# Two conditional residual layers on one core: bias tables moved to SyncE's load queue, and a new order of TensorE's first instructions

## The chip, the cores and the metric

The kernel runs on one core of one Trainium2 chip. The metric is the device time of one execution in microseconds; a profiled execution also has a span, from its first to its last instruction on the engines, which is a little shorter than its time.

## The reference

Everything is float32. `x` is 32 sequences of 64 tokens with 256 features. Each sequence has two ids: one picks a weight and a bias out of 64 (first layer), the other out of 8 (second layer).

```python
W = L0_weight[category_ids]            # 64 tables of 256 x 256
x = x + einsum('bli,bio->blo', x, W) + L0_bias[category_ids][:, None, :]
W = L1_weight[subject_id]              # 8 tables of 256 x 256, stored as (out, in)
x = x + einsum('bnh,boh->bno', x, W) + L1_bias[subject_id][:, None, :]
```

## The kernel before

The work goes by pairs of sequences: two sequences of 64 tokens fill the 128 partitions, so there are 16 pairs, loaded two at a time ("duos", 256 KB of x each).

SyncE issues every large load, in an order written by hand (lines 161 to 180): x of the first duo (`load_x`, L135), the first two of four loads of the second layer's weights W1 (`load_w1`, L141, 512 KB each, two tables a load), then it waits for the category ids, reads eight of them into registers (L144), and loads the two first-layer weights of pair 0 (`load_w0`, L152, 256 KB each), the rest of W1, pair 1's W0, x of the second duo, and so on. The four small loads go through ScalarE's queue (L235 to L238): category ids, subject ids, and the two bias tables, 64 x 256 and 8 x 256, which lie one under the other in `tables`.

TensorE's order is written by hand too (L453 to L509). It begins with `keep_warm` (L449 to L451): products of a zeroed tile, called dummies here, whose results nobody reads. Then two small products spread the ids over partitions (L457, L458); VectorE compares them with a row index and so gets the one-hot table `hot` (L338). `transpose_x(0)` (L383) turns x of the first duo, three more dummies follow, then the transposes of W1's first two tables (`transpose_w1`, L394; eight for two tables), another dummy, and the product of the one-hot table with the bias tables (L469 and L472), which waits for both bias loads and for `hot`. ScalarE and VectorE copy the transposes of W1 out of PSUM; ScalarE also cuts the gathered bias into three bfloat16 parts, with two small products between the cuts (L446).

After that come pair 0's first product (`multiply_w0`, L407), W1's tables 4 to 7, pair 1's first product, and then the steady run: per duo the transposes of x and of the first layer's result, first products (L407) and second ones (`multiply_w1`, L432 for the bias and L438). VectorE adds the residuals (L292, L313), and SyncE stores the results. A copy of the picked W1 table goes into a ring ahead of every second product (L230 on ScalarE, L284 on VectorE for the first two pairs).

Of the kernel before, what the change touches and what calls it, by code (L numbers as in the profile page):

```python
# [16 lines left out]
WARM_UP = 16  # L17
# [4 lines left out]
def two_conditional_layers(nc, x, cat, sub, w0, b0, w1, b1, out):  # L22
# [10 lines left out]
    C, S = w0.shape[0], w1.shape[0]  # L33
# [4 lines left out]
    TABLE = C + S  # L38
# [8 lines left out]
    with ExitStack() as ctx:  # L47
        def sbuf(name, shape, dtype=F32):
            return ctx.enter_context(nc.sbuf_tensor(name, shape, dtype))
# [4 lines left out]
        def sem(name):  # L54
            return ctx.enter_context(nc.semaphore(name))
# [7 lines left out]
        tables = sbuf("tables", [TABLE, D])  # L63
# [29 lines left out]
        b0_loaded = sem("b0_loaded")  # L93
        b1_loaded = sem("b1_loaded")
# [8 lines left out]
        identity_ready = sem("identity_ready")  # L103
# [28 lines left out]
        @block.sync  # L132
        def _(sp):
            def load_x(j):
                sp.dma_start(x_all[:, 2 * j:2 * j + 2, :],  # L135
                             x_pairs[2 * j:2 * j + 2].rearrange("j p d -> p j d")
                             ).then_inc(x_loaded[j], 16)

            def load_w1(i):
                group = slice(i * W1_LOAD, (i + 1) * W1_LOAD)  # L140
                sp.dma_start(w1_nat[:, group], w1_rows[:, group]).then_inc(w1_loaded[i], 16)  # L141

            def categories(quad):
                _, cats = nc.values_load_multi_w_load_instructions(  # L144
                    cat_row[0:1, 8 * quad:8 * quad + 8], engines=[SP_ENGINE],
                    min_val=0, max_val=C - 1, skip_runtime_bounds_check_because=IDS_IN_RANGE)
                return cats

            def load_w0(pair, cats):
                for h in range(2):  # L150
                    b = 2 * pair + h
                    sp.dma_start(w0_all[:, b],  # L152
                                 w0_rows[bass.ds(cats[b % 8], 1)].rearrange("c p k o -> (c p) k o")
                                 ).then_inc(w0_loaded[pair], 16)

            def store(first, last):
                sp.wait_ge(out_ready, last)
                sp.dma_start(out_pairs[first:last].rearrange("j p d -> p j d"),
                             out_all[:, first:last, :]).then_inc(out_stored, 16)

            load_x(0)
            for i in range(4 // W1_LOAD):
                load_w1(i)
            sp.wait_ge(cat_loaded, 16)
            cats = categories(0)
            load_w0(0, cats)
            for i in range(4 // W1_LOAD, S // W1_LOAD):
                load_w1(i)
            load_w0(1, cats)
            load_x(1)  # L170
            load_w0(2, cats)
            load_x(2)
            load_w0(3, cats)
            load_x(3)
            for quad in range(1, 4):
                cats = categories(quad)
                for pair in range(4 * quad, 4 * quad + 4):
                    load_w0(pair, cats)
                    if pair % 2 and pair // 2 + 2 < DUOS:
                        load_x(pair // 2 + 2)  # L180
            for j in range(DUOS - 1):
                store(2 * j, 2 * j + 2)
            store(PAIRS - 2, PAIRS - 1)
            store(PAIRS - 1, PAIRS)
            sp.wait_ge(out_stored, 16 * (DUOS + 1))
# [14 lines left out]
        def _(act):  # L200
# [33 lines left out]

            act.dma_start(cat_row[:, :], cat.rearrange("(a b) -> a b", a=1)).then_inc(cat_loaded, 16)  # L235
            act.dma_start(sub_row[:, :], sub.rearrange("(a b) -> a b", a=1)).then_inc(sub_loaded, 16)
            act.dma_start(tables[0:C, :], b0).then_inc(b0_loaded, 16)
            act.dma_start(tables[C:TABLE, :], b1).then_inc(b1_loaded, 16)  # L238
            act.wait_ge(warm_zeroed, 1)
            nc.scalar.activation(warm_act[:, :], warm[:, 0:1], COPY)  # L240
            act.wait_ge(sub_loaded, 16)
# [133 lines left out]
        def _(pe):  # L375
            def transpose_x(j):
                pe.wait_ge(x_loaded[j], 16)
                if j:
                    pe.wait_ge(xT_ready, j)
                for k in range(K):  # L380
                    for u in range(2):
                        col = (2 * k + u) * P
                        last = nc.tensor.transpose(ps_xT[:, col:col + P], x_all[:, 2 * j + u, k:D:K],  # L383
                                                   identity[:, :])
                last.then_inc(xT_filled, 1)
# [63 lines left out]
            def keep_warm(n):  # L449
                for _ in range(n):  # L450
                    nc.tensor.matmul(ps_prod1[3][:, 0:D], warm[:, 0:P], warm[:, :], start=True, stop=True)  # L451

            pe.wait_ge(warm_zeroed, 1)  # L453
            keep_warm(WARM_UP - 4)
            pe.wait_ge(ones_ready, 1)
            pe.wait_ge(ids_floated, 2)
            nc.tensor.matmul(ps_ids[0:C, :], ones_row[:, :], ids_float[:, 0, :], start=True, stop=True)  # L457
            nc.tensor.matmul(ps_ids[C:TABLE, :], ones_row[:, 0:S], ids_float[:, 1, :],  # L458
                             start=True, stop=True).then_inc(ids_spread, 1)
            pe.wait_ge(identity_ready, 1)  # L460
            transpose_x(0)
            keep_warm(3)
            for s in range(2):
                transpose_w1(s)
            keep_warm(1)
# [64 lines left out]
```

## Time and profile before

| | us |
|---|---|
| runs of the kernel | 55.58, 55.94, 60.34 (median 55.94) |
| the profiled execution | 55.67 |
| its span | 53.9 |
| TensorE's products, busy in the span | 49.8 (92%) |

The profile numbers its times from the span's start. PE is TensorE's products, PEld its weight loads (which overlap them), DVE VectorE, ACT ScalarE; SPq and ACTq are the instruction queues of SyncE and ScalarE, in which a load's row is the time that its issue took, not its transfer. A float32 product counts as two instructions in the chain and in some counts. The ends of products are modelled, so consecutive rows of PE may overlap a little.

### The profile page before, as it was taken

The numbers are of one execution on the slowest core, as the hardware profiler recorded it, in microseconds if no ns is written. First come the engines' busy times: TensorE is split into PE (matmuls) and PEld (weight loads), VectorE is DVE, ScalarE is ACT, GpSimd is POOL, SyncE is SP. The second block draws the span as 40 slices with busy tenths as digits, with TensorE's granted clock in tenths as the row PEclk, the third lists the DMA queues.
The fourth block names the chain that finished last, engine by engine and source line by source line (L and its number), as shares of the span: only waits on it lengthen the run. The fifth ranks groups of instructions, "written<-read, shape, count | busy, mean of one in ns | idle before, by whom it ended". The sixth has DMA issues, their size and how long they took to land.

```text
span 53.9 us, 1198 instructions
## 1 busy us (share of the span) xinstructions
PE 49.8 (92%) x412; PEld 34.0 (63%) x412; DVE 24.7 (46%) x62; ACT 26.0 (48%) x47; POOL 1.0 (2%) x8
## 2 busy tenths in 40 slices
PE   2999999997999999999999999999999999999900
PEld 1758978595657667666665867666576666656400
DVE  2442051649805355445443734455364346646330
ACT  0091445474489965635937490765449188000000
POOL 4200000000000000000000000000000000000000
PEclk9999999999999999999999999999999999999999
DMA  0498999999999999999999999999916001400342
GB/s 0 108 365 291 320 359 365 401 390 375 370 376 373 382 379 365 388 369 386 377 375 384 371 376 387 385 386 376 366 68 212 0 0 49 145 0 0 120 172 97
DMA packets 10170, 14.83 MB, mean 275 GB/s; under 512 B 876, under 2 KB 5044, under 8 KB 10164
## 3 DMA queue, kind: packets, MB, share of 16 engines
q1 hardware_dynamic: 10064, 14.68, 76.7%
q10 hardware_dynamic: 100, 0.07, 0.5%
q8 instruction: 3, 0.05, 0.4%
q14 instruction: 3, 0.02, 0.1%
HBM read 12.66 MB, written 2.10 MB: 274 GB/s over the span
## 4 chain that ended last, share of the span: by engine, by line
PE 71%; DMA 13%; SPq 9%; issue 2%; DVE 1%
PE ps_prod L407 26%; PE ps_prod L438 26%; DMA w_all<-in_L_cond_weight 13%; PE ps_x1T L417 8%; PE ps_xT L383 7%; PE ps_prod L432 4%; SPq L141 3%; SPq L152 3%; SPq L144 2%; SPq L135 1%; DVE out_all L313 1%
## 5 line engine op out<-in xcount | busy, mean ns | idle before, releaser
L230 ACT ACTIVATE w_ring<-w_T 128x512 f32 x30 | 17.0, 622 | 7.3 <-PE ps_prod L438 6.6
L407 PE MATMUL ps_prod<-w_all,xT_ring 128*64 128x256 f32 x128 | 15.8, 386 | 0.4 <-DMA w_all<-in_L_cond_weight 0.4
L438 PE MATMUL ps_prod<-w_ring,x1T_ring 128*64 128x256 f32 x128 | 16.1, 378 | 0.0
L407 PEld LDWEIGHTS ps_prod<-w_all,xT_ring 128*64 128x64 f32 x128 | 8.5, 136 | 4.9 <-issue 0.9
L438 PEld LDWEIGHTS ps_prod<-w_ring,x1T_ring 128*64 128x64 f32 x128 | 8.6, 136 | 3.7
L292 DVE TENSOR_TENSOR x_ring<-ps_prod,x_all 128x256 f32<-128x256 f32 x16 | 6.8, 424 | 8.6 <-PE ps_prod L407 8.6
L313 DVE TENSOR_TENSOR out_all<-ps_prod,x_ring 128x256 f32<-128x256 f32 x16 | 6.8, 424 | 8.1 <-PE ps_prod L438 8.1
L203 ACT ACTIVATE xT_ring<-ps_xT 128x512 f32<-128x512 f32 x8 | 4.8, 597 | 6.1 <-PE ps_xT L383 6.1
L383 PE MATMUL ps_xT<-identity,x_all 128*128 128x128 f32 x32 | 5.7, 304 | 0.0
L417 PE MATMUL ps_x1T<-identity,x_ring 128*128 128x128 f32 x32 | 5.4, 287 | 0.0
L305 DVE TENSOR_TENSOR x1T_ring<-ps_x1T,b_cols 128x512 f32<-128x512 f32 x7 | 4.8, 693 | 1.1 <-PE ps_x1T L417 0.8
L417 PEld LDWEIGHTS ps_x1T<-identity,x_ring 128*128 128x128 f32 x32 | 3.4, 140 | 3.1 <-issue 2.3
L383 PEld LDWEIGHTS ps_xT<-identity,x_all 128*128 128x128 f32 x32 | 4.6, 206 | 0.5 <-DMA x_all<-in_x 0.4
L451 PE MATMUL ps_prod<-warm 128*128 128x256 bf16 x16 | 3.9, 409 | 1.1 <-DVE warm L316 1.1
L272 DVE COPY w_T<-ps_prod 128x512 f32<-128x512 f32 x4 | 2.8, 692 | 4.1 <-PE ps_prod L394 4.1
L394 PE MATMUL ps_prod<-identity,w_nat 128*128 128x128 f32 x32 | 4.6, 293 | 0.0
L432 PE MATMUL ps_prod<-bias_parts,batch_hot 96*64 96x256 bf16 x32 | 4.5, 277 | 0.0
L394 PEld LDWEIGHTS ps_prod<-identity,w_nat 128*128 128x128 f32 x32 | 4.1, 156 | 0.1
L451 PEld LDWEIGHTS ps_prod<-warm 128*128 128x128 bf16 x16 | 2.2, 142 | 1.8 <-DVE warm L316 1.1
L208 ACT ACTIVATE w_T<-ps_prod 128x512 f32<-128x512 f32 x4 | 2.5, 632 | 1.6 <-PE ps_prod L394 1.5
L432 PEld LDWEIGHTS ps_prod<-bias_parts,batch_hot 96*64 96x64 bf16 x32 | 1.8, 109 | 1.4 <-issue 0.2
L240 ACT ACT_TABLE_LOAD x1 | 1.3, 1283 | 2.7 <-issue 2.7
(34 smaller groups left out, 10.4 us busy)
## 6 DMA issues: line engine op xcount, KB each, us to landing
w_all<-in_L_cond_weight SPq DMA_DIRECT2D x32, 256.0 KB, 8.4
x_all<-in_x SPq DMA_DIRECT2D x8, 256.0 KB, 8.6
w_nat<-in_L_cond_weight SPq DMA_DIRECT2D x4, 512.0 KB, 5.9
out<-out_all SPq DMA_DIRECT2D x7, 256.0 KB, 6.2
out<-out_all SPq DMA_DIRECT2D x2, 128.0 KB, 1.7
tables<-in_L_cond_bias ACTq DMA_DIRECT2D x1, 64.0 KB, 4.7
cat_row<-in_itok_B ACTq DMA_DIRECT2D x1, 0.1 KB
sub_row<-in_itok_B ACTq DMA_DIRECT2D x1, 0.1 KB
```

What stands on the lines that cost most here:

```text
L203: nc.scalar.activation(xT_ring[:, j % 2].rearrange("p k u t -> p (k u t)"), ps_xT[:, :], COPY).then_inc(xT_ready, 1)
L230: last = nc.scalar.activation(w1_ring[:, b % 8].rearrange("p k o -> p (k o)"), w1_T[:, bass.ds(subs[b % 8], 1)].rearrange("p a k o -> p (a ...
L292: nc.vector.tensor_tensor(x1_ring[:, pair % 4, :], ps_prod0[pair % 2][:, 0:D], x_all[:, pair, :], ALU.add).then_inc(x1_ready, 1)
L305: nc.vector.tensor_tensor(x1T_ring[:, j % 2].rearrange("p k u (h l) -> p k (u h) l", h=2), ps_x1T[:, :].rearrange("p (k b l) -> p k b l", ...
L313: nc.vector.tensor_tensor(out_all[:, pair, :], ps_prod1[pair % 4][:, 0:D], x1_ring[:, pair % 4, :], ALU.add).then_inc(out_ready, 1)
L383: last = nc.tensor.transpose(ps_xT[:, col:col + P], x_all[:, 2 * j + u, k:D:K], identity[:, :])
L394: last = nc.tensor.transpose(ps_prod1[s % 4][:, col:col + P], w1_nat[:, s, m, kh * P:(kh + 1) * P], identity[:, :])
L407: last = nc.tensor.matmul(ps_prod0[pair % 2][half, 0:D], xT_ring[:, j % 2, k, u, half], w0_all[:, 2 * pair + h, k, :], start=(k == 0), sto ...
L417: last = nc.tensor.transpose(ps_x1T[:, col:col + P], x1_ring[:, pair % 4, k * P:(k + 1) * P], identity[:, :])
L432: nc.tensor.matmul(ps_prod1[pair % 4][half, 0:D], batch_hot[:, b:b + 1].to_broadcast([PARTS * B, L]), bias_parts[:, :], start=True, stop=F ...
L438: last = nc.tensor.matmul(ps_prod1[pair % 4][half, 0:D], x1T_ring[:, j % 2, k, u, half], w1_ring[:, (2 * pair + h) % 8, k, :], start=False ...
L451: nc.tensor.matmul(ps_prod1[3][:, 0:D], warm[:, 0:P], warm[:, :], start=True, stop=True)
```

## The change

Three edits. The two loads of bias tables go from ScalarE's queue to SyncE's, behind the first two W1 loads and in front of the wait for the category ids. TensorE begins with 16 dummies in place of 12, with x's transposes right behind them and two more dummies behind these. The two products that spread the ids come after that, and two dummies stand behind them where three stood behind x's transposes.

```diff
@@ sync @@
             load_x(0)
             for i in range(4 // W1_LOAD):
                 load_w1(i)
+            sp.dma_start(tables[0:C, :], b0).then_inc(b0_loaded, 16)
+            sp.dma_start(tables[C:TABLE, :], b1).then_inc(b1_loaded, 16)
             sp.wait_ge(cat_loaded, 16)
             cats = categories(0)
             load_w0(0, cats)
@@ scalar @@
             act.dma_start(sub_row[:, :], sub.rearrange("(a b) -> a b", a=1)).then_inc(sub_loaded, 16)
-            act.dma_start(tables[0:C, :], b0).then_inc(b0_loaded, 16)
-            act.dma_start(tables[C:TABLE, :], b1).then_inc(b1_loaded, 16)
@@ tensor @@
             pe.wait_ge(warm_zeroed, 1)
-            keep_warm(WARM_UP - 4)
+            keep_warm(WARM_UP)
+            pe.wait_ge(identity_ready, 1)
+            transpose_x(0)
+            keep_warm(2)
             pe.wait_ge(ones_ready, 1)
             pe.wait_ge(ids_floated, 2)
             nc.tensor.matmul(ps_ids[0:C, :], ones_row[:, :], ids_float[:, 0, :], start=True, stop=True)
             nc.tensor.matmul(ps_ids[C:TABLE, :], ones_row[:, 0:S], ids_float[:, 1, :],
                              start=True, stop=True).then_inc(ids_spread, 1)
-            pe.wait_ge(identity_ready, 1)
-            transpose_x(0)
-            keep_warm(3)
+            keep_warm(2)
             for s in range(2):
                 transpose_w1(s)
```

On TensorE, at the start of the program, as a difference of the two kernels (`warm` is the dummies' tile, `ids_float` the ids, `ps_xT` the transposes of x, `w_nat` W1 as loaded; the changed kernel's lines lie one to three further down):

```order
-L451 MATMUL ps_prod<-warm 128x256 x12
-L457 MATMUL ps_prod<-ids_float,ones_row 64x32
-L458 MATMUL ps_prod<-ids_float,ones_row 8x32
+L451 MATMUL ps_prod<-warm 128x256 x16
 L383 MATMUL ps_xT<-identity,x_all 128x128 x4
-L451 MATMUL ps_prod<-warm 128x256 x3
+L451 MATMUL ps_prod<-warm 128x256 x2
+L460 MATMUL ps_prod<-ids_float,ones_row 64x32
+L461 MATMUL ps_prod<-ids_float,ones_row 8x32
+L451 MATMUL ps_prod<-warm 128x256 x2
 L394 MATMUL ps_prod<-identity,w_nat 128x128 x8
```

The ids' two products have moved behind x's transposes, and there are 20 dummies in front of W1's transposes where there were 15.

On SyncE, at the start of its program (the row of `cat_row` is the read of ids into registers, behind the wait for them):

```order
 L135 DMA x_all<-in_x 128x2x256
 L141 DMA w_nat<-in_L_cond_weight 128x2x512 x2
+L164 DMA tables<-in_L_cond_bias 64x256
+L165 DMA tables<-in_L_cond_bias 8x256
 L144 TENSOR_LOAD cat_row
 L152 ISA
```

Two issues now stand between W1's first loads and the read of the ids; everything that SyncE issues later comes behind them.

## Rows read from the trace of the kernel before

**Rows 1.** The page's head: span and instructions.

```profile
span 53.9 us, 1198 instructions
```

**Rows 2.** The chain that ended last, in order of time: start us, us, what.

```profile
0.75 0.44 SPq L135
...
6.07 6.96 DMA w_all<-in_L_cond_weight
...
13.16 1.08 PE ps_prod L407 x8
...
50.40 0.89 PE ps_prod L438 x8
```

**Rows 3.** Timeline, TensorE to 13.2 us: start, us, engine, line, what, count [idle before].

```profile
1.06 2.74 PE L451 MATMUL ps_prod<-warm 128*128 128x256 bf16 x12 [1.06 <-DVE warm L316]
...
3.73 0.42 PE L457 MATMUL ps_prod<-ids_float,ones_row 1*64 1x32 f32 x2
...
4.28 1.13 PE L383 MATMUL ps_xT<-identity,x_all 128*128 128x128 f32 x4
...
5.21 0.84 PE L451 MATMUL ps_prod<-warm 128*128 128x256 bf16 x3
...
5.85 1.48 PE L394 MATMUL ps_prod<-identity,w_nat 128*128 128x128 f32 x8
...
7.28 0.60 PE L469 MATMUL ps_prod<-tables,hot 72*96 72x256 f32 x2
...
8.36 1.09 PE L394 MATMUL ps_prod<-identity,w_nat 128*128 128x128 f32 x8
...
13.13 0.66 PEld L407 LDWEIGHTS ps_prod<-w_all,xT_ring 128*64 128x64 f32 x8 [0.59 <-issue]
13.16 1.08 PE L407 MATMUL ps_prod<-w_all,xT_ring 128*64 128x256 f32 x8 [0.38 <-DMA w_all<-in_L_cond_weight]
```

**Rows 4.** Tile ps_prod to 8 us: min/median/max ns, first and last start us.

```profile
L394 PE MATMUL ps_prod<-identity,w_nat x8: 272/352/417, 5.8 to 7.1; 128*128 128x128 f32 x8
```

**Rows 5.** Timeline, VectorE: the comparison that makes the one-hot table.

```profile
4.46 0.31 DVE L338 TENSOR_SCALAR hot<-ps_prod,row_index 72x96 f32<-72x96 f32 x1 [0.40 <-PE ps_prod L458]
```

**Rows 6.** Timeline, the issues of SyncE and ScalarE.

```profile
1.25 0.97 SPq L141 DMA_DIRECT2D w_nat<-in_L_cond_weight  x2
1.32 0.23 ACTq L236 DMA_DIRECT2D sub_row<-in_itok_B  x1
...
1.59 0.60 ACTq L237 DMA_DIRECT2D tables<-in_L_cond_bias  x1
...
2.23 0.48 ACTq L238 DMA_DIRECT2D tables<-in_L_cond_bias  x1
...
3.43 0.90 SPq L152 DMA_DIRECT2D w_all<-in_L_cond_weight  x2
```

**Rows 7.** Tiles w_nat, tables, w_all: issues begun by 4 us, each with its landing below.

```profile
L141 SPq DMA_DIRECT2D w_nat<-in_L_cond_weight x2: 458/460/462, 1.3 to 1.8; - x2
...
DMA to landing us min/median/max: 3.9/4.8/5.8
...
L237 ACTq DMA_DIRECT2D tables<-in_L_cond_bias x1: 600/600/600, 1.6 to 1.6; - x1
...
DMA to landing us min/median/max: 4.7/4.7/4.7
...
L152 SPq DMA_DIRECT2D w_all<-in_L_cond_weight x2: 356/358/360, 3.4 to 4.0; - x2
...
DMA to landing us min/median/max: 4.6/4.8/5.0
```

**Rows 8.** Stretches: us, then busy us (count) by engine, PEclk, DMA share, GB/s.

```profile
1.50:2.00 0.50, 0.50 (x4) 0.38 (x3) 0.44 (x2) 0.00 (x0) 0.24 (x2) 1.00 0.10 29
2.00:4.40 2.40, 2.40 (x14) 1.45 (x13) 0.77 (x5) 1.49 (x2) 0.00 (x0) 1.00 0.93 316
4.40:6.60 2.20, 2.20 (x11) 2.00 (x12) 0.31 (x1) 0.60 (x1) 0.00 (x0) 1.00 0.94 292
...
8.40:13.00 4.60, 4.39 (x37) 3.42 (x36) 2.54 (x6) 2.95 (x6) 0.00 (x0) 1.00 1.05 389
```

## What was predicted

> **What bounds the kernel now.** I read the page's head first, then the chain of waits, then the timeline of the start, because the change touches nothing behind it. The profiled execution took 55.67 us; its span is 53.9 us [rows 1], so 1.77 us lie around the span. The chain [rows 2] has three parts. First SyncE issues loads from 0.75 us on. Then one transfer, the second half of pair 1's W0 (issued at 6.07 us), lands 6.96 us later at 13.03 us. Then TensorE runs from 13.16 us to 51.29 us (50.40 + 0.89) without a wait in the chain, and one VectorE addition and the last store end it. So a change ahead of 13.16 us moves the end by exactly what it moves that start, and nothing else of it counts. The start is the later of two things: the landing of that W0, and TensorE being done with the last W1 transposes. The timeline shows that the landing is the later one by little: TensorE sat idle for 0.38 us in front of the product, its weight loader for 0.59 us [rows 3].
>
> That makes the three parts of the start worth the following. SyncE's issue is ahead of the landing by almost 7 us: the queue is full. TensorE has 0.38 us to spare (by the modelled ends) or 0.59 us (by the loader). I use the smaller.
>
> The clock has to be read from durations, since the granted clock reads 1.00 in every stretch. W1's first eight transposes, which begin between 5.8 and 7.1 us, last between 417 and 272 ns with 352 in the middle, so about half of them at each level, 1.2 and 2.4 GHz [rows 4]; four at 0.23 us apart from 5.85 us put the rise at about 6.8 us. Before it rose the engine had run dummies from 1.06 us, the ids' products, x's transposes, three dummies and half of the first eight W1 transposes [rows 3].
>
> **The change part by part.**
>
> *TensorE's row.* One half-clock dummy takes (2.74 - 0.42) / 11 = 0.211 us in the row of 12, where 0.42 us is the length of one (the three later ones last 0.84 = 0.42 + 2 x 0.21) [rows 3]. The four transposes of x take 5.21 - 4.28 = 0.93 us at half clock, the ids' products 4.28 - 3.73 = 0.55 us. Eight W1 transposes at full clock take 8 x (1.09 - 0.27) / 7 = 0.94 us. With the clock rising where it rose before, the new order runs:
> - 16 dummies from 1.06 us: to 4.44 us. x has landed by then, since its transposes began at 4.28 us before.
> - x's transposes to 5.37, two dummies to 5.79, the ids to 6.34, two dummies to 6.76 us.
> - W1's first eight transposes, now wholly at full clock, to 7.70 us; one dummy at full clock, half of 0.211 us: 7.81 us.
>
> There the bias product starts; before, it started at 7.28 us [rows 3]. So TensorE is 0.53 us late: five dummies more (12 + 3 against 16 + 2 + 2) cost 1.06 us at half clock, less 0.14 us for the hole between the first dummies and the ids (3.59 to 3.73), less 0.38 us because W1's first transposes and the dummy behind them now run wholly at full clock (1.05 us against 7.28 - 5.85 = 1.43). If the clock rises earlier, at 4.4 us say, the row is done by about 6.9 us. The comparison on VectorE that the bias product also needs began 0.73 us after the ids' products (4.46 against 3.73), took 0.31 us, and would end near 6.8 us [rows 3, 5]: hidden behind W1's transposes in either case.
>
> *Bias tables.* ScalarE issued them at 1.59 and 2.23 us; the larger one landed 4.7 us after its issue, at 6.3 us, while SyncE's second W1 load, issued at about 1.8 us, took 5.8 us, to 7.6 us [rows 6, 7]. SyncE's loads land in the order of their issue here (W1's first at 3.9 us after 1.25 us, then the second, then pair 0's W0 at 3.43 + 4.6 = 8.03 us). So the tables, now behind both W1 loads and in front of W0, should land between 7.6 and 8.0 us. I take 7.6 us, the end nearest to W1's row, because their 72 KB moved among W1's bytes before and now moves behind them: the sum of both is the same. At 7.6 us they are hidden by TensorE's own 7.81 us. At 8.0 us the bias product is 0.72 us late.
>
> The Trainium skill ("DMA: Bandwidth & Descriptors", Queues, rings and completion order) says that each DMA engine goes round its queues by packets, so a short transfer on a queue of its own goes in between a long one's packets, and one on the same queue starts behind it. The landing of 6.3 us ahead of W1's 7.6 us agrees with it. By it the move alone delays the tables by over a microsecond; the rule speaks against this part of the change.
>
> *SyncE's queue.* Two more issues stand in front of W0. SyncE's own W1 issues took 0.97 / 2 = 0.49 us each; the bounds are ScalarE's 0.23 us for sub_row and 0.60 + 0.48 us for the tables themselves [rows 6]. So 0.46 to 1.08 us; I take 1.0 us, near the rows of the same size. Every later load is issued 1.0 us later: the first W0 at 4.4 instead of 3.43 us, pair 1's second half at 7.1 instead of 6.07 us. What hides this is the queue. In front of the first W0 stand 256 + 2 x 512 + 72 KB, 1.38 MB. By 4.40 us 0.5 x 29 + 2.4 x 316 = 773 KB had moved, by 6.60 us 2.2 x 292 = 642 KB more, 1.42 MB [rows 8]. So the queue holds work until about 6.5 us. The first load's bytes were hardly moving before 2.0 us though it was issued at 0.75 us; with 1.25 us of delay the first W0 has bytes ready at 5.7 us, 0.8 us before the queue would be empty. Then the landing at 13.03 us stays, since the same bytes stand ahead of it. If that cover were gone, all of the 1.0 us would come: pair 1's W0 at 14.0 us, 0.87 us behind 13.16.
>
> *ScalarE* loses two issues (1.08 us) and loads its function table earlier; its first real work waits for x's transposes, so I cost it at nothing. Those end near 5.6 us, as before (4.28 + 1.13 = 5.41).
>
> **Sum.** TensorE is 0.53 us late at the bias product and I see no wait behind it that would take this up before the start at 13.16 us, so it is 0.53 us late at W1's end; 0.38 us of that is covered by the wait for W0. The start moves by 0.15 us: 55.67 + 0.15 = 55.8 us. With the loader's 0.59 us as the cover it is 55.67 us; with the tables at 8.0 us it is 55.67 + 0.72 - 0.38 = 56.0 us. The profiled execution is 0.27 us below the median of the runs shown (55.94), and 0.09 above the lowest. About 2% (1.1 us) is what a measurement of this kernel can tell from no change.
>
> **Rivals.**
>
> 1. *Both sides of the start come earlier* (faster). Between 4.40 and 6.60 us the queue moved 292 GB/s against 389 later [rows 8]; (389 - 292) x 2.2 = 213 KB, 0.55 us at the later rate. This is the stretch in which the tables of the other queue lay among W1's packets. If the tables were the reason and the new order has no such hole, W0 lands near 12.5 us. TensorE must then also be early, which needs the clock up by 5 us. The start is then bound by TensorE at its old 12.78 us: 55.67 - 0.38 = 55.3 us. Against it: 72 KB is little for such a hole.
>
> 2. *SyncE starves the queue* (slower). The mechanism of the 1.0 us above; it decides once W0's first bytes are ready later than 6.5 us. For it: the queue already runs below its rate from 4.40 us. Against: 0.8 us to spare. Price 0.3 to 0.87 us, up to 56.5 us.
>
> 3. *The clock rises late* (slower, beyond 2%). If the clock stays low past W1's first transposes, 16 of them cost 16 x (0.232 - 0.117) = 1.8 us more (0.93 / 4 = 0.232 each), the bias products about 0.7 us more: 0.53 + 2.5 - 0.38 = 2.6 us, 58.3 us; it decides where the low clock still stands at 7.8 us. Against it: the row of after has fewer holes than that of before, and there the clock rose in the midst of transposes [rows 4].
> The Trainium skill ("TensorE: Matmul & The Clock Gate", Part 4: PE-mode transpose) says that transposes do not count as busy in the way products do and that the full clock does not engage for them. By that rule x's transposes inside the row would be a break in it and W1's would run slow to their end; rows 4 show W1's transposes going from 417 to 272 ns on their way, so the trace does not bear the rule out here.
>
> 4. *The row changes nothing of the clock, or changes it for nothing.* If the clock rises earlier, TensorE only waits longer: for the tables (7.6 us, 0.32 us behind 7.28, within the 0.38 us) and then for W0. 55.67 us, no change.
>
> **How the numbers follow.** Forecast (late by 0.0 to 0.35 us, 55.7 to 56.0): 0.57. Rival 4 (55.6 to 55.7): 0.15. Rival 1 (55.2 to 55.5): 0.11. Rival 2 (56.0 to 56.6): 0.11. Rival 3 (57 to 58.3): 0.06. The range from 55.2 to 56.8 leaves out rival 3 and a little of the spread of the measurement at either end. Faster by over 2% (under 54.6 us) would need a start before 12.1 us, which no case gives: 0.03 for what I do not see. Slower by over 2%: rival 3 and the worst end of rival 2: 0.07. Within: 0.90.
>
> **What would show it.** In the profile of the changed kernel: the bias product near 7.8 us and the tables' landing near 7.6 us; the first W0 issued near 4.4 us, with no fall of the moved bytes around 5.5 to 6.5 us; the product of pair 1's W0 starting at 13.1 to 13.4 us with TensorE's wait for it gone or nearly; from there to TensorE's end the same 38.1 us. I am wrong if this stretch changes length, if W0 of pair 1 lands away from 13.0 us by over 0.3 us, or if W1's first transposes run at 417 ns throughout.

## The result, and the profile after

The changed kernel took 56.91 us in the median (56.02 to 57.72, 26 runs), the kernel before in the same rounds 55.90 us. The ratio of the two is 1.0125, with a 95% interval from 1.009 to 1.016: some 0.7 us slower by the ratio and 1.0 us by the medians, where 0.15 us were forecast; the median lies 0.1 us beyond the top of the range. (A ratio here is formed from the runs within 1.5% of the fastest of their kernel, which for the changed kernel is about half of them, so it can differ from the quotient of the medians.) The profiled execution took 56.56 us, with a span of 54.8; before, 55.67 and 53.9.

The chain of waits of the changed kernel, in order of time (start us, us, what):

```profile
4.39 0.39 SPq L152
...
7.02 6.83 DMA w_all<-in_L_cond_weight
13.84 0.14 issue
13.98 1.08 PE ps_prod L407 x8
...
51.30 0.89 PE ps_prod L438 x8
```

It has the same links as [rows 2]. From the start of pair 1's product to TensorE's end it is 38.2 us (51.30 + 0.89 - 13.98), as before. So nearly all of the loss is in front of the product: it starts at 13.98 us, 0.82 us later than in [rows 2], and the transfer that releases it lands at 13.84 us instead of 13.03.

Was TensorE late? Its timeline to 14 us, the rows that answer to [rows 3]:

```profile
1.06 3.60 PE L451 MATMUL ps_prod<-warm 128*128 128x256 bf16 x16 [1.06 <-DVE warm L316]
4.45 1.06 PE L383 MATMUL ps_xT<-identity,x_all 128*128 128x128 f32 x4
5.31 0.63 PE L451 MATMUL ps_prod<-warm 128*128 128x256 bf16 x2
5.87 0.38 PE L460 MATMUL ps_prod<-ids_float,ones_row 1*64 1x32 f32 x2
...
6.56 1.04 PE L394 MATMUL ps_prod<-identity,w_nat 128*128 128x128 f32 x8
7.43 0.27 PE L451 MATMUL ps_prod<-warm 128*128 128x256 bf16 x1
...
7.80 0.64 PE L470 MATMUL ps_prod<-tables,hot 72*96 72x256 f32 x2
...
13.98 1.08 PE L407 MATMUL ps_prod<-w_all,xT_ring 128*64 128x256 f32 x8 [0.37 <-DMA w_all<-in_L_cond_weight]
```

Up to 7.80 us the row runs as forecast, a little better: the eight transposes of W1 from 6.56 us take 1.04 us, which is full clock throughout ([rows 4] has half of them at 417 ns). TensorE was done with its dummy by about 7.54 us and waited for the bias tables until 7.80. Its wait in front of pair 1's product is 0.37 us, as long as before (0.38): it was late by 0.52 us at the bias product, and yet it waited. The W0 of pair 1 had become later still.

SyncE's queue shows when the loads were issued; compare [rows 6]:

```profile
2.27 0.56 SPq L164 DMA_DIRECT2D tables<-in_L_cond_bias  x1
2.87 0.52 SPq L165 DMA_DIRECT2D tables<-in_L_cond_bias  x1
...
4.39 0.92 SPq L152 DMA_DIRECT2D w_all<-in_L_cond_weight  x2
5.36 0.94 SPq L141 DMA_DIRECT2D w_nat<-in_L_cond_weight  x2
6.48 0.89 SPq L152 DMA_DIRECT2D w_all<-in_L_cond_weight  x2
7.42 0.85 SPq L135 DMA_DIRECT2D x_all<-in_x  x1
```

The first W0 is issued at 4.39 us (forecast 4.4). The tile view of the two halves of pair 0's W0, issued at 4.39 and 4.97 us:

```profile
L152 SPq DMA_DIRECT2D w_all<-in_L_cond_weight x1: 393/393/393, 4.4 to 4.4; - x1
...
DMA to landing us min/median/max: 3.6/3.6/3.6
```

```profile
L152 SPq DMA_DIRECT2D w_all<-in_L_cond_weight x1: 343/343/343, 5.0 to 5.0; - x1
...
DMA to landing us min/median/max: 4.4/4.4/4.4
```

By this view the first half landed at 7.99 us; before, it landed at 8.03 [rows 7]. The second, and TensorE needs both, landed at 9.37 us where [rows 7] have 3.97 + 5.0 = 8.97: 0.4 us late. So the cover that I counted held for the first half alone. In the second profile of the changed kernel (below) both halves had landed by 8.6 us and pair 1's W0 was later still, so there the loss lies wholly behind pair 0's W0. The stretches of the changed kernel (us, busy us by engine, PEclk, DMA share, GB/s):

```profile
1.50:2.00 0.50, 0.50 (x4) 0.38 (x3) 0.48 (x3) 0.45 (x1) 0.24 (x2) 1.00 0.16 49
2.00:4.40 2.40, 2.40 (x13) 1.73 (x12) 0.73 (x5) 1.04 (x2) 0.00 (x0) 1.00 1.11 331
4.40:6.60 2.20, 2.20 (x15) 1.62 (x14) 0.09 (x1) 0.60 (x1) 0.00 (x0) 1.00 0.95 318
6.60:9.60 3.00, 2.91 (x23) 2.26 (x21) 1.14 (x3) 1.00 (x2) 0.00 (x0) 1.00 1.02 263
9.60:13.00 3.40, 3.37 (x28) 2.42 (x27) 1.81 (x4) 1.95 (x4) 0.00 (x0) 1.00 1.02 379
```

And those of the kernel before, cut in the same places:

```profile
6.60:9.60 3.00, 3.00 (x24) 2.40 (x24) 1.03 (x3) 1.55 (x3) 0.00 (x0) 1.00 1.02 363
9.60:13.00 3.40, 3.19 (x27) 2.40 (x27) 2.21 (x5) 2.02 (x5) 0.00 (x0) 1.00 1.05 388
```

From 6.6 to 9.6 us the loads moved 263 GB/s where they moved 363 before: (363 - 263) x 3.0 = 300 KB less. Up to 6.6 us the changed kernel had been ahead by 103 KB (0.5 x 20 + 2.4 x 15 + 2.2 x 26), and behind 9.6 us it lost another 3.4 x 9 = 31 KB. That leaves 228 KB by 13.0 us, 0.60 us at 379 GB/s, of the 0.81 us by which W0 landed later. For the rest one has to look at how a load lands: in 16 counts, which the kernel waits for and whose times the trace holds, so in 32 for the two halves of a pair's W0. Pair 1's came in from 11.92 to 13.84 us with the middle at 12.77; before, from 11.39 to 13.03 with the middle at 12.25. The middle is 0.52 us later and the last 0.81 us: the parts of a load have also drifted apart, and the product waits for the last.

The DMA share is the same as before, 1.02. It is an average that can exceed 1 (1.11 from 2.0 to 4.4 us), so it does not by itself rule out that one engine or another stood empty. The packets' records, which have the start and the length of each, tell more. From 7.2 to 9.6 us 16.3 packets of 1 KB or more were under way on average and never fewer than 14, much as before (16.2); the core has 16 DMA engines. But 5.1 of them were packets that took over 0.3 us, where before it was 0.9. So in this execution the queue had not run dry; packets took longer.

### The profile page after: what moved, and what is told of

Its sections match the earlier page's. It is cut to its first block, busy times and chain, and to the rows that moved or that the text cites. A ratio compares the mean times of both kernels' runs of the same rounds, so it can differ in the third digit from the quotient of the medians.

```text
span 54.8 us, 1208 instructions
## 1 busy us (share of the span) xinstructions
PE 50.6 (92%) x417; PEld 34.4 (63%) x417; DVE 24.7 (45%) x62; ACT 26.0 (47%) x47; POOL 1.0 (2%) x8
## 4 chain that ended last, share of the span: by engine, by line
PE 70%; DMA 12%; SPq 10%; issue 2%; DVE 1%
PE ps_prod L407 26%; PE ps_prod L438 25%; DMA w_all<-in_L_cond_weight 12%; PE ps_x1T L417 8%; PE ps_xT L383 6%; PE ps_prod L432 4%; SPq L141 3%; SPq L152 3%; SPq L144 1%; SPq L164 1%; SPq L165 1%; SPq L135 1%; DVE out_all L313 1%
## 5 line engine op out<-in xcount | busy, mean ns | idle before, releaser
L438 PE MATMUL ps_prod<-w_ring,x1T_ring 128*64 128x256 f32 x128 | 16.2, 378 | 0.0
L451 PE MATMUL ps_prod<-warm 128*128 128x256 bf16 x21 | 4.9, 399 | 1.1 <-DVE warm L316 1.1
L451 PEld LDWEIGHTS ps_prod<-warm 128*128 128x128 bf16 x21 | 2.8, 140 | 2.0 <-DVE warm L316 1.1
L394 PEld LDWEIGHTS ps_prod<-identity,w_nat 128*128 128x128 f32 x32 | 3.5, 141 | 0.3 <-DMA w_nat<-in_L_cond_weight 0.3
L219 ACT ACTIVATE bias_parts<-ps_prod 96x256 bf16<-96x256 f32 x3 | 1.1, 379 | 2.1 <-PE ps_x1T L473 1.2
(34 smaller groups left out, 10.5 us busy)
```

Of the source, the lines that this page charges most:

```text
L394: last = nc.tensor.transpose(ps_prod1[s % 4][:, col:col + P], w1_nat[:, s, m, kh * P:(kh + 1) * P], identity[:, :])
L438: last = nc.tensor.matmul(ps_prod1[pair % 4][half, 0:D], x1T_ring[:, j % 2, k, u, half], w1_ring[:, (2 * pair + h) % 8, k, :], start=False ...
```

## The experiments

The question was what makes this slow stretch, called the hole below. Theories: the delay of SyncE's issues by the two new ones; the tables' bytes among SyncE's; TensorE's new order. Each rival has runs in which it is alone.

### Each part alone

**Tables only.** The two loads on SyncE's queue, TensorE's order as before.

```diff
-            act.dma_start(tables[0:C, :], b0).then_inc(b0_loaded, 16)
-            act.dma_start(tables[C:TABLE, :], b1).then_inc(b1_loaded, 16)
+            sp.dma_start(tables[0:C, :], b0).then_inc(b0_loaded, 16)
+            sp.dma_start(tables[C:TABLE, :], b1).then_inc(b1_loaded, 16)
```

> The kernel before with the tables' two loads on SyncE alone; TensorE's order as before. If SyncE's queue is the whole cause (by later issue or by what lies in the ring): +0.6 to +0.8 us on the kernel before, as the full change, with pair 1's W0 landing near 13.8 us and TensorE waiting for it 0.5 us or more. If TensorE's order is the cause: within 0.2 us of the kernel before.

Measured: 56.76 us against 56.26 of the kernel before, ratio 1.010 (1.002 to 1.018). The profile has the hole (241 GB/s from 6.6 to 9.6 us). Its execution took 59.03 us, since there TensorE ran at the low clock until about 14 us; the granted clock reads 1.00 throughout, but the timeline shows it by the length of W1's transposes, where the last row is back at the short ones:

```profile
6.04 1.91 PE L394 MATMUL ps_prod<-identity,w_nat 128*128 128x128 f32 x8
...
10.39 1.97 PE L394 MATMUL ps_prod<-identity,w_nat 128*128 128x128 f32 x8
...
14.28 1.04 PE L394 MATMUL ps_prod<-identity,w_nat 128*128 128x128 f32 x8
```

**TensorE's order only.** The tables stay with ScalarE; the diff is the tensor part of the change alone.

> TensorE's new order alone; the tables stay on ScalarE's queue. If SyncE's queue is the whole cause: within 0.2 us of the kernel before, pair 1's W0 landing at 13.0 us, and the wait for it shortened from 0.38 us to under 0.1 us since TensorE comes 0.5 us later. If TensorE's order has a part: +0.3 us or more.

Measured: 56.18 us against 56.26, ratio 1.007 (1.0005 to 1.014). No hole (350 GB/s). The bias product begins at 7.50 us, W0 lands at 13.11 us, and TensorE's wait for it shrinks, as I had reckoned:

```profile
13.24 1.08 PE L407 MATMUL ps_prod<-w_all,xT_ring 128*64 128x256 f32 x8 [0.24 <-DMA w_all<-in_L_cond_weight]
```

So the new order alone leaves the start where it was, within 0.1 us, and the hole belongs to the tables' move. From the start of pair 1's product to TensorE's end it takes 38.3 us here, 0.2 us more than before, which with the 0.08 us makes up this execution's 55.96 against 55.67 us. Whether the two losses overlap or add up (0.7% and 1.0%, together 1.25%) their intervals do not settle.

**The delay without the move.** Nothing is moved; SyncE waits for ScalarE's load of the subject ids ahead of its read of the ids.

```diff
+            sp.wait_ge(sub_loaded, 16)
             sp.wait_ge(cat_loaded, 16)
```

> The kernel before with one more wait on SyncE, for the subject ids (landed at 3.2 to 3.4 us in both traces), ahead of the read of the category ids; the tables stay on ScalarE's queue. It puts the first W0's issue near 4.4 us as the change does, without a byte more in the queue. If the later issue is the cause: +0.6 to +0.8 us, pair 1's W0 landing near 13.8 us. If the tables in SyncE's ring are the cause: within 0.2 us of the kernel before, W0 landing near 13.0 us.

Measured: 57.28 us against 56.26, ratio 1.019 (1.010 to 1.028). The first W0 is issued at 4.55 us, the rate from 6.6 to 9.6 us is 259 GB/s, W0 of pair 1 lands at 14.64 us. With the order and the tables of the kernel before, the delay makes the hole by itself. Its loss is no smaller than the change's; whether it is larger the two intervals, which overlap, leave open.

**No tables at all.** `tables` is zeroed by VectorE and not loaded, so both biases are left out of the result.

> The kernel before without the loads of the bias tables: they are zeroed by VectorE, so both biases are left out of the result. If the tables' small packets make the holes in the queue's rate (292 GB/s from 4.4 to 6.6 us): that stretch above 350 GB/s, pair 1's W0 landing near 12.5 us, and the time down by up to 0.38 us. If not: the hole stays, W0 lands near 12.9 us (72 KB less), the time within 0.2 us.

Measured: 56.09 us, between 54.47 and 58.43, against 56.26; ratio 0.977 (0.968 to 0.986). The medians are only 0.3% apart and the ratio rests on three executions, so the size of the gain is not settled; I read the profile alone. From 4.4 to 6.6 us the rate stays at 298 GB/s, close to the 292 of [rows 8], so the tables did not cause that dip and rival 1's ground falls. W0 of pair 1 lands at 12.60 us, 0.43 earlier than before. The first W0 is issued at 3.19 us, 0.24 us earlier, because the read of the ids takes 0.73 us in place of 0.95; the 72 KB that are missing are 0.19 us at 388 GB/s. The two add up to the 0.43 us, and then nothing is left for a mixing of the queues. That an earlier issue brings the landing forward by as much is an assumption, though: with the tables by GpSimd, below, the first W0 goes out as early (3.21 us) and pair 1's lands late.

### How much delay, and whose

These runs have TensorE's new order, and the tables with ScalarE where nothing else is said.

**A delay of three lengths.** SyncE waits, ahead of the ids, for TensorE's 8th, 9th or 10th dummy; `keep_warm` lets that dummy raise a semaphore.

```diff
+            sp.wait_ge(dummy_done, 1)
             sp.wait_ge(cat_loaded, 16)
```

The 8th:

> TensorE's new order, tables on ScalarE's queue, and SyncE waits for the eighth dummy (about 2.95 us) before it reads the ids: every load behind that is issued about 0.55 us later, without another byte in SyncE's queue. If the later issue is the cause and its cost grows with the delay: +0.3 to +0.6 us on the kernel with the new order alone (56.18 us), pair 1's W0 landing near 13.4 us. If what lies in SyncE's ring is the cause: as that kernel, W0 landing near 13.1 us.

The 9th:

> TensorE's new order, tables on ScalarE's queue, SyncE waits for the ninth dummy (about 3.2 us), W0 issued near 4.1 us, 0.75 us late. Between the half wait (56.19 us) and the full one (57.19 us): if the cost grows evenly, 56.6 to 56.8 us; if there is a step, at one of the two ends.

The 10th:

> The same with a wait for the tenth dummy (about 3.4 us), so that the first W0 is issued at about 4.4 us as in the full change. If the later issue is the cause: the time of the full change, 56.6 to 57.3 us, pair 1's W0 landing near 13.8 us or later. If the ring is the cause: 56.0 to 56.4 us, as the kernel with the new order alone.

Measured: the first W0 is issued at 3.90, 4.11 and 4.33 us, and W0 of pair 1 lands at 12.8, 14.03 and 14.88 us. The times are 56.19 us against 55.68 (ratio 1.012, 1.008 to 1.016), 56.47 against 55.80 (1.008, 1.004 to 1.013) and 57.19 against 55.68 (1.027, 1.022 to 1.032). The stretch from 6.6 to 9.6 us, first with the 8th, then with the 10th dummy:

```profile
6.60:9.60 3.00, 3.00 (x25) 2.47 (x23) 1.05 (x3) 1.38 (x3) 0.00 (x0) 1.00 1.04 390
```

```profile
6.60:9.60 3.00, 3.00 (x23) 2.58 (x22) 1.23 (x3) 1.01 (x2) 0.00 (x0) 1.00 0.79 231
```

The price does not rise with the delay in proportion: half a microsecond costs nothing in the profile, nine tenths cost 1.8 us of landing. The profile of the 8th dummy's run is a lucky one, however: it took 55.59 us, the fastest of six timings, and the other five lie between 55.99 and 56.40, so that the kernel is 1.2% slower all the same. With the longest wait part of the DMA engines' time is unoccupied too (0.79).

**One table instead of two.** Only the 8-row table goes to SyncE's queue; 0.5 us of issue instead of 1.1.

```diff
-            act.dma_start(tables[C:TABLE, :], b1).then_inc(b1_loaded, 16)
+            sp.dma_start(tables[C:TABLE, :], b1).then_inc(b1_loaded, 16)
```

> TensorE's new order; of the two tables only the small one (8 rows, 8 KB) goes through SyncE, the large one stays on ScalarE's queue. SyncE loses about 0.55 us, as with the wait for the eighth dummy. If the delay has a step between 0.5 and 1.0 us: no hole, 56.0 to 56.4 us. If one table in SyncE's ring is enough to make the hole: 56.6 us or more, W0 landing at 13.6 us or later.

Measured: 56.29 us against 55.80, ratio 1.008 (1.004 to 1.011). First W0 at 3.89 us, no hole (376 GB/s), W0 of pair 1 at 13.18 us. It agrees with the 8th dummy's run.

**The tables by GpSimd.**

```diff
-            act.dma_start(tables[0:C, :], b0).then_inc(b0_loaded, 16)
-            act.dma_start(tables[C:TABLE, :], b1).then_inc(b1_loaded, 16)
+            pool.dma_start(tables[0:C, :], b0).then_inc(b0_loaded, 16)
+            pool.dma_start(tables[C:TABLE, :], b1).then_inc(b1_loaded, 16)
```

> TensorE's new order with the tables' two loads issued by GpSimd, so that neither SyncE's nor ScalarE's queue carries them. If the later issue is the cause, SyncE's issues stand as before and the time is at most that of the kernel with the new order alone (56.0 to 56.4 us). If the tables' packets disturb the queue from wherever they come, the same holes from 4.4 to 6.6 us stay; if ScalarE's issues held SyncE up, the ids are read faster (0.75 us in place of 0.95) and W0 lands 0.2 to 0.4 us earlier: 55.6 to 56.0 us.

Measured: 56.30 us against 55.68, ratio 1.010 (1.006 to 1.015). SyncE issues early (first W0 at 3.21 us) and there is no hole from 6.6 to 9.6 us (369 GB/s). TensorE waits 0.73 us for the tables, which land at 7.7 us. And W0 of pair 1 lands at 13.73 us, although it was issued earlier than before. So a late SyncE is not the only way to lose this time. The counts of the landings show where it went here: of the 16 of x's second duo, 14 had come in by 13.67 us (before, all 16 by 13.75), the last two at 14.35 and 14.48 us; and of the second W1 load's, two already trailed at 8.21 and 8.29 us behind 14 by 7.48. Two parts of each load are late, and the load with them. Why these two are I have not explained.

**The change once more**, unchanged, as a measure of how far two calls agree.

> The full change once more, as the measure for the three others on the same chip: 56.5 to 57.3 us, pair 1's W0 landing near 13.8 us, a hole in the queue's rate between 6.5 and 9.6 us.

Measured: 56.73 us against 55.80, ratio 1.012 (1.008 to 1.017); the hole again (264 GB/s), W0 of pair 1 at 14.24 us.

### Which load's delay counts

**The change, with the third W1 load ahead of the ids.**

```diff
             sp.dma_start(tables[C:TABLE, :], b1).then_inc(b1_loaded, 16)
+            load_w1(2)
             sp.wait_ge(cat_loaded, 16)
```

> The full change with the third W1 load issued ahead of the read of the ids: 512 KB more in the queue while SyncE waits and reads, the first W0 issued 0.45 us later still. If the queue runs short because too few bytes stand in it while SyncE pauses, the hole shrinks and pair 1's W0 lands near 13.0 to 13.3 us: 55.9 to 56.4 us. If the later issue of W0 costs whatever stands ahead of it: 57 us or more, W0 landing at 13.8 us or later.

Measured: 56.41 us against 55.68, ratio 1.015 (1.010 to 1.020). The first W0 is issued at 4.80 us, later than in the change, but the hole is gone (362 GB/s) and W0 of pair 1 lands at 13.0 us. The time is lost elsewhere: TensorE stands 1.12 us for the tables (landed at 7.63 us), so pair 1's product begins at 13.61 us.

**The tables behind the first W0**, so that pair 0's W0 is on time and the third W1 load is not.

```diff
             load_w0(0, cats)
+            sp.dma_start(tables[0:C, :], b0).then_inc(b0_loaded, 16)
+            sp.dma_start(tables[C:TABLE, :], b1).then_inc(b1_loaded, 16)
```

> The full change with the tables issued behind pair 0's W0 in place of ahead of the read: pair 0's W0 goes out at 3.4 us as before, the rest of W1 and pair 1's W0 1.1 us late as in the change. If the pause ahead of the first W0 makes the hole: none from 6.5 to 9.6 us, pair 1's W0 landing by 13.2 us; the bias tables land near 8.7 us and TensorE waits for them about 1 us, so 56.3 to 56.8 us for that reason alone. If any delay of 1 us on SyncE makes it: the hole is there and W0 lands at 13.8 us or later.

Measured: 59.12 us against 55.80. I had thought until then that it was the pause ahead of the first W0; that theory fell here. The first W0 is issued at 3.21 us and the hole is there (270 GB/s). The tables land only at 9.07 us, and TensorE stands 2.36 us without work. Its granted clock still reads 1.00 from 9.37 to 11.25 us and then falls to the lower level (0.51 below). That is most of the loss:

```profile
9.37 0.64 PE L470 MATMUL ps_prod<-tables,hot 72*96 72x256 f32 x2 [2.36 <-DMA tables<-in_L_cond_bias]
```

```profile
11.60:14.80 3.20, 3.20 (x15) 1.81 (x14) 1.11 (x2) 0.98 (x3) 0.00 (x0) 0.51 1.06 382
```

**Only what stands behind W1 late.** The tables with ScalarE; SyncE waits for the ids' products behind the last W1 load.

```diff
             for i in range(4 // W1_LOAD, S // W1_LOAD):
                 load_w1(i)
+            sp.wait_ge(ids_spread, 1)
             load_w0(1, cats)
```

> The new order of TensorE with the tables on ScalarE's queue; SyncE waits for the ids' products (about 6.3 us) between the last W1 load and pair 1's W0, so that all W1 loads and pair 0's W0 are issued on time and only pair 1's W0 and what follows come about 1 us late. Theory A (what counts is that the third W1 load is issued by about 4.9 us): no hole, 350 GB/s or more from 6.6 to 9.6 us, W0 of pair 1 landed by 13.3 us, 56.2 us and no more than 0.8% above the kernel before. Theory B (a delay of about 1 us anywhere in SyncE's row leaves the hole): under 300 GB/s somewhere between 6.6 and 10.6 us, W0 of pair 1 at 13.8 us or later, 56.8 us or more.

Measured: 56.11 us against 56.11, ratio 1.004 (0.9998 to 1.008). Pair 1's W0 is issued at 6.66 us in place of 5.50, and lands at 13.0 us all the same. No hole, and no wait in front of the product:

```profile
6.60:9.60 3.00, 3.00 (x23) 2.58 (x22) 1.23 (x3) 1.00 (x2) 0.00 (x0) 1.00 1.03 373
```

```profile
13.27 1.08 PE L408 MATMUL ps_prod<-w_all,xT_ring 128*64 128x256 f32 x8
```

**Only W1's second half and what follows late.** SyncE waits for x's transposes between pair 0's W0 and the third W1 load.

```diff
             load_w0(0, cats)
+            sp.wait_ge(xT_filled, 1)
             for i in range(4 // W1_LOAD, S // W1_LOAD):
```

> As the run with the wait behind W1, but SyncE waits for x's transposes (about 5.4 us) between pair 0's W0, which is issued on time at 3.4 us, and the third W1 load, which comes at about 5.5 us in place of 4.4. Theory A (the third W1 load's lateness makes the hole): 270 GB/s or less from 6.6 to 9.6 us, ten or more 2 KB packets of over 0.5 us, W0 of pair 1 at 13.8 us or later, 56.8 us or more. Theory C (the first W0's lateness, or the read of the ids behind the tables, makes it): 350 GB/s or more, W0 at 13.3 us or earlier, 56.2 us.

Measured: 56.15 us against 56.11, ratio 1.007 (1.002 to 1.012). The third W1 load is issued at 5.54 us. The profile lies between the two theories: half a hole, and W0 of pair 1 at 13.51 us. The timings do not tell this kernel from TensorE's order only (ratio 1.007 as well).

```profile
6.60:9.60 3.00, 3.00 (x26) 2.40 (x24) 0.98 (x4) 1.47 (x3) 0.00 (x0) 1.00 0.94 320
```

```profile
7.17 6.34 DMA w_all<-in_L_cond_weight
13.51 0.14 issue
```

### Attempts at a faster version

All four issue three W1 loads ahead of the read of the ids, with the tables on ScalarE's queue.

```diff
-            for i in range(4 // W1_LOAD):
+            for i in range(3):
                 load_w1(i)
...
-            for i in range(4 // W1_LOAD, S // W1_LOAD):
-                load_w1(i)
+            load_w1(3)
```

With TensorE's new order:

> TensorE's new order, tables on ScalarE's queue, the third W1 load ahead of the read. If the holes from 4.4 to 8.4 us in every kernel so far come of the short queue: all of them shrink, pair 1's W0 lands near 12.5 us, and TensorE, not W0, sets the start at 12.9 us: 55.3 to 55.8 us. If only the long pause makes a hole: 55.8 to 56.2 us, as with the new order alone.

With the order of the kernel before:

> The kernel before with only the third W1 load ahead of the read of the ids. If the short queue costs the kernel before something too: pair 1's W0 near 12.5 us, TensorE's start 12.8 us, 0.2 to 0.4 us under the kernel before. If not: within 0.1 us.

With the new order and 16 dummies ahead of W1's transposes in place of 20 (both pairs behind the first 16 left out):

> The kernel with the new order and the third W1 load ahead, without the two dummies behind x's transposes and the two behind the ids (16 + 1 are left). If TensorE's lateness sets the start once W0 comes early: 0.2 to 0.4 us under the kernel with all dummies. If W0 still sets it: the same time. If the four dummies raise the clock: 0.5 us over it or more, with W1's first transposes at 417 ns.

With the new order and the wait for the 10th dummy:

> The kernel with the full wait and TensorE's new order, but the third W1 load issued ahead of the wait and the read; W0's issue stays at about 4.33 us. If the cost of the wait is a queue with too few bytes in it: no hole from 7.2 to 10.4 us, pair 1's W0 landing by 13.3 us, 55.9 to 56.4 us against 57.19. If it is the late issue of W0 whatever is queued: W0 at 14 us or later, 56.9 us or more.

Measured, against 56.05 us: 57.03 (ratio 1.014, 1.008 to 1.019), 57.81 (1.022, 1.011 to 1.033), 57.97 (1.014, 1.002 to 1.026) and 58.57 us (1.021, 1.010 to 1.032). None gains. The late hole is gone or smaller (389, 391, 370 and 329 GB/s from 6.6 to 9.6 us), but an earlier one takes its place: 261, 194, 255 and 271 GB/s from 4.4 to 6.6 us. Pair 0's W0 now lands at 10.8 to 11.3 us, and in all but the third TensorE stands idle for it. In the third it is at the low clock instead: W1's first eight transposes take 1.97 us in place of 1.04, as they would if the four dummies left out were needed to raise the clock, and three of its six timings are over 58 us. In the fourth run:

```profile
11.08 1.69 PE L408 MATMUL ps_prod<-w_all,xT_ring 128*64 128x256 f32 x8 [1.55 <-DMA w_all<-in_L_cond_weight]
```

```profile
11.60:14.80 3.20, 3.20 (x16) 2.41 (x13) 0.42 (x1) 1.01 (x2) 0.00 (x0) 0.50 1.06 379
```

After 1.55 us without work the granted clock falls at about 11.4 us to 0.50, the lower level, for over 3 us; the eight products that follow take 1.69 us instead of 1.08.

### The runs side by side

One profile of each kernel; "long" counts SyncE's 2 KB packets under way between 6.5 and 10.5 us that took over 0.5 us (their median is 84 ns), with the longest. Sorted by the issue of the third W1 load.

| run | first W0 issued, us | third W1 issued, us | GB/s, 6.6 to 9.6 us | DMA share | long (longest, ns) | pair 1's W0 landed, us |
|---|---|---|---|---|---|---|
| third W1 ahead of the ids | 4.80 | 3.43 | 362 | 1.03 | 0 (289) | 13.0 |
| wait behind W1 | 3.41 | 4.36 | 373 | 1.03 | 0 (454) | 13.0 |
| TensorE's order only | 3.42 | 4.37 | 350 | 0.97 | 2 (540) | 13.11 |
| the kernel before | 3.43 | 4.38 | 363 | 1.02 | 4 (621) | 13.03 |
| 8th dummy | 3.90 | 4.84 | 390 | 1.04 | 0 (445) | 12.8 |
| one table | 3.89 | 4.85 | 376 | 1.03 | 2 (633) | 13.18 |
| 9th dummy | 4.11 | 5.06 | 335 | 1.02 | 7 (1284) | 14.03 |
| 10th dummy | 4.33 | 5.27 | 231 | 0.79 | 12 (1134) | 14.88 |
| tables behind W0 | 3.21 | 5.33 | 270 | 0.99 | 8 (1807) | 13.9 |
| the change | 4.39 | 5.36 | 263 | 1.02 | 11 (1609) | 13.84 |
| tables only (TensorE at the low clock) | 4.39 | 5.36 | 241 | 0.97 | 14 (1599) | 14.8 |
| the change again | 4.41 | 5.38 | 264 | 1.00 | 16 (978) | 14.24 |
| delay without the move | 4.55 | 5.50 | 259 | 0.86 | 7 (1260) | 14.64 |
| wait ahead of the third W1 | 3.41 | 5.54 | 320 | 0.94 | 0 (495) | 13.51 |

In these fourteen profiles the third W1 load parts the two groups: issued by 4.85 us, W0 of pair 1 lands by 13.2 us; issued at 5.06 us or later, it lands at 13.5 us or later. The first W0 does not part them: it may be issued at 4.80 us without harm and at 3.21 us with it. Nor does pair 1's own W0: 1.2 us later it lands in time (the wait behind W1). The last row says that W1's lateness alone makes only about 0.4 us (13.51 against 13.11), half of what the change loses. The rule is one of these fourteen and not of all: five profiles left out of the table have the third W1 load out early and pair 1's W0 late all the same. They are the four attempts (issued at 2.26 us, landed at 13.49 to 14.0 us), with their hole ahead of 6.6 us, and the tables by GpSimd (4.14 and 13.73 us), with no hole in either stretch (287 GB/s from 4.4 to 6.6 us, 292 before) but two late parts.

The packets under way from 7.2 to 9.6 us show that there are two kinds of hole. On average they were 15.2 to 16.5 in the first six profiles of the table, and so they were in the change's two (16.3 and 15.2), with the tables behind W0 (15.3) and with the 9th dummy (16.2), where it is mostly the slow packets that cost. But they fell to 11.4 with the 10th dummy, 12.5 with the delay without the move, 14.0 with the tables only and 14.4 with the wait ahead of the third W1. There part of the engines' time went empty.

Nor does an execution's time follow from its landing alone: with one table and with the wait behind W1, TensorE needs 38.8 and 38.7 us from pair 1's product to its end in place of 38.1, with a wait near 22.1 us in both.

## Why the prediction was wrong

**The step that failed** is the one on SyncE's queue, "What hides this is the queue", with its end "Then the landing at 13.03 us stays, since the same bytes stand ahead of it". I sized it at 0; it is 0.81 us. The delay itself came out as worked out: the first W0 issued at 4.39 us, forecast 4.4. The cover was counted for that first load, and there it held for one half: pair 0's W0 was complete 0.4 us late. I then took it for every load behind. Counted in the same way it would have held there too: in front of the third W1 load, issued at 5.36 us, stand 256 + 2 x 512 + 72 + 2 x 256 KB, 1.91 MB; by 6.6 us, when with 1.25 us of delay its first bytes are ready, 0.5 x 49 + 2.4 x 331 + 2.2 x 318 = 1.52 MB had moved. That leaves 0.39 MB in the queue, 1.0 us at 379 GB/s. Yet from there on the rate fell. Bytes in the queue were the wrong measure of cover.

**Rival 2** named the place, the delay of SyncE, and the price: 0.87 us at its upper end, up to 56.5 us. Its mechanism, W0's first bytes coming when the queue is empty, is not what the change's profile shows: the first half of W0 on time, DMA share 1.02, 16.3 packets under way. In the runs with the 10th dummy (share 0.79, 11.4 packets) and with the delay alone (0.86, 12.5) much of the loss is empty time, as rival 2 would have it, from about 7.2 us on. That the delay is the cause is shown, by the run that has it and nothing else of the change. That it acts mainly by way of the loads of W1's second half is not shown, only made likely: the three runs that moved one load at a time agree in direction, the last of them with half the size in its profile and nothing in its timings.

**TensorE's row** ended at 7.80 us for 7.81, but that it fits so well is luck. The clock rose about 0.5 us earlier than assumed (the two dummies from 6.33 us take 0.23 us in place of 0.42), and the engine was done at 7.54 us, as with the order alone, where the bias product begins at 7.50. What it had won it spent on waiting for the tables, forecast for 7.6 us: the larger one landed at 7.5 (2.27 + 5.2), the last count that the trace has of the smaller one came at 7.71, and the product followed 0.09 us behind. The new order alone moved pair 1's product by 0.08 us in its profile, forecast 0.15.

**Rival 1** has lost its ground: without the tables the dip from 4.4 to 6.6 us stays. **Rival 3** did not occur. **Rival 4** did, in TensorE's part, hidden behind the later W0. **The stretch behind the start** is 38.2 us, forecast 38.1.

On the issues the Trainium skill ("DMA: Bandwidth & Descriptors", Issuing engines are not separate DMA queues) says that sharing out DMAs over issuing engines saves only the sequencer's time, which is usually small relative to the transfer. Here that time was 0.56 + 0.52 us for 72 KB, and giving it back to one engine cost 0.8 us of the start: in this kernel the sequencer's time was the dear part.

What stays open: why packets take so long when SyncE's issues come 0.7 us late or more, and why the engines run partly empty in some of these kernels and not in others. The packets' records do not name their DMA engine, so whether it is always the same ones that run out of work could not be seen. That the parts of a load drift apart can: the 16 counts of x's second duo spread over 0.94 us in the kernel before and 0.84 to 1.25 us in the other five kernels of the table's upper part, but over 1.25 and 1.73 us in the two profiles of the change, 1.74 with the 9th dummy and 2.27 with the 10th. Each row of the table is one execution; how often a kernel meets the hole is not known.

## What to carry to other kernels

When issues are put in front of a row of loads, check the cover of each load behind them to its last part, not only the first bytes of the first: here the first half of W0 landed on time, and what was issued behind it paid. Try it by delaying single loads with a wait, which needs two lines; and set the profile's time beside the other timings before you read it, since one profile can be the luckiest execution of its kernel. Where the start is the later of two engines, time one part each.

## What the runs showed of the hardware that I had not expected

- A load lands with the last of its 16 counts. With two of them late by 0.7 us, in the run with the tables by GpSimd, W0 came 0.7 us late although the bytes moved at 369 GB/s.
- With SyncE about 1 us late, single 2 KB packets took up to 1.0 to 1.8 us (median 0.084; up to 0.62 before), and the load rate fell to 231 to 270 GB/s over 3 us, in the change's own profile with 16.3 packets under way, in the deepest hole with 11.4. SyncE's own issues slowed in the same stretch: the issue of x's second duo took 0.85 us at 7.42 us, and 0.56 us at 6.48 us in the kernel before.
- TensorE fell to the lower clock in the three profiles with an idle stretch of 1.55, 1.58 or 2.36 us, and stayed there for over 3 us (0.50 and 0.51 granted); behind the longest of them it fell only about 2 us after the engine had begun again. After 1.34 us, in the kernel before with three W1 loads ahead, it did not fall.
- The new order has a gain that the medians hide. In these rounds the kernel before took over 58 us in 15 of 129 timings, the changed kernel in none of 38 and TensorE's order only in none of 12. One execution over 58 us with the order of before was profiled, that of the tables only (59.03 us), and there the clock was low until about 14 us; that it was so in the others too is not shown.
